# First attention layer: output product made once and kept, query and key levels moved to ScalarE

### What does this kernel compute?

```python
def _pot_scale(x):                      # a power of two, from the largest magnitude of the whole tensor
    m = jnp.maximum(jnp.max(jnp.abs(x)), 1e-08)
    return jnp.exp2(jnp.ceil(jnp.log2(m / INT8_MAX)))
def fq_floor(x):
    s = _pot_scale(x)
    return jnp.clip(jnp.floor(x / s), -128.0, INT8_MAX) * s
...
qkv = fq_floor(fq_floor(h) @ fq_round(w_qkv))
q, k, v = jnp.split(qkv, 3, axis=-1)
...
dots = fq_floor(jnp.einsum('bhnd,bhmd->bhnm', q, k) * temp)
attn = fq_floor(jax.nn.softmax(dots, axis=-1))
out = jnp.einsum('bhnm,bhmd->bhnd', attn, v)
out = out.transpose(0, 2, 1, 3).reshape(B, N, HEADS * DIM_HEAD)
out = fq_floor(fq_floor(out) @ fq_round(w_out))
...
x = _layernorm(x + out, axis=-1)
```

### Which lines change?

In `qd`, ScalarE makes the levels from PSUM (with scale and bias, the bias being a new column `low_...`), and VectorE casts them to bf16 behind the two score maxima of the round. In `ow`, ScalarE copies each chunk of the product from PSUM into the SBUF space of attention outputs already used, VectorE takes the maximum from the copy, and the rows of `x` are loaded beside it. In `yl` there is no product: ScalarE makes levels from the copy, two chunks ahead, VectorE adds a whole chunk with one instruction, and the rest is as before.

```diff
@@ absolute_scale
+                    ch.link(V.tensor_scalar(col("low_" + name), col("c_" + name), 0.5, -0.5, ALU.mult, ALU.add))
@@ stage qd, order of VectorE: products_first False, of TensorE: True
-                        if p + 1 < NPAIR:
+                        if p + 1 < NPAIR and products_first:
                             products_of((p + 1) * UN + i)
                         for b in range(i * NB // UN, (i + 1) * NB // UN):
                             dots_of(p, b)
+                        if p + 1 < NPAIR and not products_first:
+                            products_of((p + 1) * UN + i)
@@ stage qd, VectorE
-                        V.tensor_scalar(lv[:, m % 2, 0:hi - lo, :], psum[:, 2 * (m % 2):2 * (m % 2) + hi - lo, :], col("off_qkv"), col("c_qkv"),
-                                        ALU.add, ALU.mult).then_inc(lv_ready, 1)
+                        dve.wait_ge(lv_ready, m + 1)
+                        V.tensor_copy(qk[:, oc, lo * D:hi * D], lv[:, m % 2, 0:hi - lo, :].rearrange("p a n -> p (a n)")).then_inc(moved, 1)
@@ stage qd, ScalarE
-                        act.wait_ge(lv_ready, m + 1)
-                        S.copy(qk[:, oc, lo * D:hi * D], lv[:, m % 2, 0:hi - lo, :].rearrange("p a n -> p (a n)")).then_inc(moved, 1)
+                        act.wait_ge(mm_done, m + 1)
+                        if m >= 2:
+                            act.wait_ge(moved, m - 1)
+                        S.activation(lv[:, m % 2, 0:hi - lo, :], psum[:, 2 * (m % 2):2 * (m % 2) + hi - lo, :], ACT.Identity,
+                                     bias=col("low_qkv"), scale=col("c_qkv")).then_inc(lv_ready, 1)
@@ stage ow; x_chunk(c) is oT[:, 0:4, rows of c], y_chunk(c) is oT[:, 4:8, rows of c]
+                        sp.wait_ge(levelled, c + 1)
+                        sp.dma_start(x_chunk(c), rows_of_x(x_d, c)).then_inc(x_in, 16)
...
+                        act.wait_ge(mm_done, c + 1)
+                        S.copy(y_chunk(c), psum[:, c % 2 * LG:(c % 2 + 1) * LG, :]).then_inc(y_kept, 1)
...
-                        dve.wait_ge(mm_done, c + 1)
-                        V.tensor_reduce(part[:, c:c + 1], psum[:, c % 2 * LG:(c % 2 + 1) * LG, :], axis=AX.XY, op=ALU.max,
-                                        apply_absolute_value=True).then_inc(max_taken, 1)
+                        dve.wait_ge(y_kept, c + 1)
+                        V.tensor_reduce(part[:, c:c + 1], y_chunk(c), axis=AX.XY, op=ALU.max, apply_absolute_value=True)
@@ stage yl (product by TensorE and loads of x removed)
-                            V.tensor_scalar(ylv[:, t % LG, :], psum[:, t % 8, :], col("off_y"), col("c_y"), ALU.add, ALU.mult).then_inc(y_read, 1)
...
-                            done = V.scalar_tensor_tensor(X[:, t, :], ylv[:, t % LG, :], col("s_y"), X[:, t, :], ALU.mult, ALU.add)
+                        V.scalar_tensor_tensor(x_chunk(i), ylv[:, i % LEVELS_AHEAD, :, :], col("s_y"), x_chunk(i), ALU.mult, ALU.add).then_inc(added, 1)
...
+                        S.activation(ylv[:, i % LEVELS_AHEAD, :, :], y_chunk(i), ACT.Identity, bias=col("low_y"), scale=col("c_y")).then_inc(y_levelled, 1)
```

More of the change, by code:

```diff
@@ L579, in piece, with in_order @@
                 return p + (NPAIR if i >= len(PIECES) else 0), PIECES[i % len(PIECES)]
-            def in_order(products_of, dots_of):
+            def in_order(products_of, dots_of, products_first):
                 for m in range(UN):
@@ L617, in dots_of @@
                         last.then_inc(d_mm, 1)
-                    in_order(products_of, dots_of)
+                    in_order(products_of, dots_of, True)
                 @block.vector
@@ L623, in products_of @@
                         oc, (lo, hi) = piece(m)
-                        dve.wait_ge(mm_done, m + 1)
-                        if m >= 2:
-                            dve.wait_ge(moved, m - 1)
-                        V.tensor_scalar(lv[:, m % 2, 0:hi - lo, :], psum[:, 2 * (m % 2):2 * (m % 2) + hi - lo, :], col("off_qkv"), col("c_qkv"),
-                                        ALU.add, ALU.mult).then_inc(lv_ready, 1)
+                        dve.wait_ge(lv_ready, m + 1)
+                        V.tensor_copy(qk[:, oc, lo * D:hi * D], lv[:, m % 2, 0:hi - lo, :].rearrange("p a n -> p (a n)")).then_inc(moved, 1)
                     def dots_of(p, b):
@@ L637, in _ @@
                     dve.wait_ge(cleared, 1)
-                    in_order(products_of, dots_of)
+                    in_order(products_of, dots_of, False)
                 @block.scalar
@@ L1000, in decoder_kernel, with chunk_in_place, x_chunk, y_chunk @@
         absolute_scale("o", part[:, 0:IN1 // P], "out_raw")
-        oq = sb("out_levels_T", [P, IN1 // P, T], BF16, L1)
+        def chunk_in_place(c, first, count):
+            return oT[:, first:first + count, c * LG * P:(c + 1) * LG * P]
+        def x_chunk(c):
+            return chunk_in_place(c, 0, LG)
+        def y_chunk(c):
+            return chunk_in_place(c, LG, LG)
+        def rows_of_x(table, i):
+            return table.rearrange("(t p) d -> p t d", p=P)[:, i * LG:(i + 1) * LG, :]
         with ExitStack() as st:
+            oq = sb("out_levels_T", [P, IN1 // P, T], BF16, st)
             lv = sb("out_levels", [P, IN1 // P, LG * P], I16, st)
-            with phase("ow", "lv", "oq", "mm", "ym") as (block, (levelled, oq_ready, mm_done, max_taken)):
+            with phase("ow", "lv", "oq", "mm", "yk", "x") as (block, (levelled, oq_ready, mm_done, y_kept, x_in)):
+                @block.sync
+                def _(sp):
+                    for c in range(NCH1):
+                        sp.wait_ge(levelled, c + 1)
+                        sp.dma_start(x_chunk(c), rows_of_x(x_d, c)).then_inc(x_in, 16)
+                    sp.wait_ge(x_in, 16 * NCH1)
+                @block.scalar
+                def _(act):
+                    for c in range(NCH1):
+                        act.wait_ge(mm_done, c + 1)
+                        S.copy(y_chunk(c), psum[:, c % 2 * LG:(c % 2 + 1) * LG, :]).then_inc(y_kept, 1)
                 @block.vector
@@ L1026, in _ @@
                         if c >= 2:
-                            pe.wait_ge(max_taken, c - 1)
+                            pe.wait_ge(y_kept, c - 1)
                         for t in range(LG):
@@ L1033, in _ @@
                         last.then_inc(mm_done, 1)
-        OT.close()
         products("y_raw", [col("s_o"), col("s_wout")])
@@ L1038, in decoder_kernel @@
         with ExitStack() as st:
-            X = sb("x_rows", [P, TT, D], F32, st)
-            ylv = sb("y_levels", [P, LG, D], I16, st)
+            LEVELS_AHEAD = 2
+            ylv = sb("y_levels", [P, LEVELS_AHEAD, LG, D], I16, st)
             stat = sb("ln_stat", [P, TT, 8], F32, st)
             pieces = sb("ln_parts_of_rows", [P, TT, 6], F32, st)
-            with phase("yl", "mm", "yr", "ch", "var", "std", "rdy", "nrm", "o", *[f"x{i}" for i in range(NCH1)]) as (block, (
-                    mm_done, y_read, chs, var_done, std_done, scale_ready, normed, rows_out, *x_in)):
+            with phase("yl", "yl", "xy", "ch", "var", "std", "rdy", "nrm", "o") as (block, (
+                    y_levelled, added, chs, var_done, std_done, scale_ready, normed, rows_out)):
                 def chunk(i):
                     return slice(i * LG, (i + 1) * LG)
-                def rows_of_x(table, i):
-                    return table.rearrange("(t p) d -> p t d", p=P)[:, chunk(i), :]
                 @block.sync
@@ L1053, in _ @@
                     for i in range(NCH1):
-                        sp.dma_start(X[:, chunk(i), :], rows_of_x(x_d, i)).then_inc(x_in[i], 16)
-                    for i in range(NCH1):
                         sp.wait_ge(normed, i + 1)
-                        sp.dma_start(rows_of_x(x1_d, i), X[:, chunk(i), :]).then_inc(rows_out, 16)
+                        sp.dma_start(rows_of_x(x1_d, i), x_chunk(i)).then_inc(rows_out, 16)
                     sp.wait_ge(rows_out, 16 * NCH1)
[L1060 to L1068, removed]
                 @block.vector
@@ L1083, in _ @@
                     for i in range(NCH1):
-                        tiles = range(i * LG, (i + 1) * LG)
-                        for t in tiles:
-                            dve.wait_ge(mm_done, t + 1)
-                            V.tensor_scalar(ylv[:, t % LG, :], psum[:, t % 8, :], col("off_y"), col("c_y"), ALU.add, ALU.mult).then_inc(y_read, 1)
-                        dve.wait_ge(y_read, (i + 1) * LG)
-                        dve.wait_ge(x_in[i], 16)
-                        for t in tiles:
-                            done = V.scalar_tensor_tensor(X[:, t, :], ylv[:, t % LG, :], col("s_y"), X[:, t, :], ALU.mult, ALU.add)
+                        dve.wait_ge(y_levelled, i + 1)
+                        V.scalar_tensor_tensor(x_chunk(i), ylv[:, i % LEVELS_AHEAD, :, :], col("s_y"), x_chunk(i), ALU.mult, ALU.add).then_inc(added, 1)
+                        dve.wait_ge(added, i + 1)
+                        for t in range(LG):
```

(13 more changed lines are left out.)

### What did one profiled run look like?

The page is one execution under the profiler, slowest core; times in us unless marked ns, Lnnn a source line. Parts: engine busy times, 40 slices in busy tenths (PEclk is TensorE's granted clock), DMA queues, the critical chain, the costliest instruction groups (busy, mean ns, idle before and its releaser), DMA issues. The chain is left out here.

```text
span 4236.8 us, 76941 instructions
## 1 busy us (share of the span) xinstructions
PE 3414.0 (81%) x30914; PEld 2544.5 (60%) x30914; DVE 2515.7 (59%) x3831; ACT 1629.3 (38%) x3064; POOL 873.8 (21%) x710
## 2 busy tenths in 40 slices
PE   0787753269656999999999999959993399999994
PEld 0343331146325788888888888735552299999993
DVE  8669879979873555555555555537764133333333
ACT  2222269968122343343444344322221233333333
POOL 0000012200000443343443344320112311111110
PEclk9999775555687999999999999969996699999997
DMA  4500033333032000110100110031101433333325
GB/s 154 184 1 1 9 111 107 95 92 95 12 140 88 21 29 29 43 43 29 30 29 29 47 39 29 10 74 31 41 21 55 177 91 87 87 84 84 84 44 153
DMA packets 140175, 276.56 MB, mean 65 GB/s; under 512 B 43464, under 2 KB 43464, under 8 KB 135776
## 3 DMA queue, kind: packets, MB, share of 16 engines
q1 hardware_dynamic: 124208, 239.60, 18.0%
q0 software_dynamic: 14592, 30.44, 4.1%
q10 hardware_dynamic: 1072, 2.10, 0.2%
HBM read 158.02 MB, written 102.23 MB: 61 GB/s over the span
## 5 line engine op out<-in xcount | busy, mean ns | idle before, releaser
L1636 DVE TENSOR_REDUCE arena<-psum 112x4 f32<-112x1504 f32 x256 | 441.6, 1725 | 531.0 <-PE psum L1455 531.0
L1359 POOL TENSOR_TENSOR arena<-arena 125x896 f32<-125x896 f32 x128 | 269.8, 2108 | 830.6 <-ACT arena L1599 637.5
L1599 ACT ACTIVATE arena<-psum 125x1792 f32<-125x1792 f32 x192 | 320.3, 1668 | 160.7 <-PE psum L1469 160.7
L1367 POOL TENSOR_TENSOR arena<-arena 125x896 f32<-125x896 f32 x128 | 269.7, 2107 | 221.2 <-ACT arena L1599 216.2
L2389 POOL DMA_INDIRECT x_plus_h_rows<-arena x72 | 114.6, 1592 | 731.1 <-DVE arena L2560 726.7
L2550 DVE TENSOR_TENSOR gelu_T_rest<-arena,gelu_T_high 128x384 fp32r<-128x384 f32 (+1 forms) x192 | 104.7, 547 | 269.0 <-ACT gelu_T_high L2496 269.0
L2411 PE MATMUL psum<-tokens_T_high,w_high 128*128 128x384 f32 (+1 forms) x768 | 255.4, 333 | 1.6 <-DVE tokens_T_rest L2525 1.6
L2413 PE MATMUL psum<-tokens_T_high,w_rest 128*128 128x384 f32 (+1 forms) x768 | 254.8, 332 | 0.0
L2412 PE MATMUL psum<-tokens_T_rest,w_high 128*128 128x384 f32 (+1 forms) x768 | 254.5, 331 | 0.0
L821 ACT ACTIVATE arena<-arena,scales 112x224 bf16<-112x224 uint8 x512 | 239.7, 470 | 2.1
L760 PE MATMUL psum<-arena 64*112 64x224 bf16 x512 | 79.2, 410 | 191.3 <-DVE arena L780 178.6
(11 more groups left out here) (361 smaller groups left out, 8813.2 us busy)
## 6 DMA issues: line engine op xcount, KB each, us to landing
arena<-L_ffn_moe_w SPq DMA_DIRECT2D x16, 2048.0 KB, 10.8
arena<-ctx SPq DMA_DIRECT2D x16, 1500.0 KB
rows_by_slot<-arena SPq DMA_DIRECT2D x1, 18200.0 KB, 52.0
arena<-x SPq DMA_DIRECT2D x14, 1024.0 KB, 13.2
arena<-arena SPq DMA_DIRECT2D x16, 896.0 KB, 7.0
arena<-x_after_attn SPq DMA_DIRECT2D x32, 448.0 KB, 16.3
dots_ints<-arena SPq DMA_DIRECT2D x16, 784.0 KB, 4.8
arena<-dots_ints SPq DMA_DIRECT2D x16, 784.0 KB, 5.5
```

What stands on the lines that cost most here:

```text
L1359: G.tensor_tensor(some_exps[:, r, :, :], prob[:, t, :, 0:NS], prob[:, t, :, NS:2 * NS], ALU.add).then_inc(paired, 1)
L1367: G.tensor_tensor(some_exps[:, 0, :, :], some_exps[:, 0, :, :], prob[:, 1, :, s * NS:(s + 1) * NS], ALU.add).then_inc(paired, 1)
L1599: S.activation(prob[:, t, :, :], score_psum(MC, 2 * NS), ACT.Exp, scale=SCALE2).then_inc(exp_done, 1)
L1636: return V.tensor_reduce(rmx[:, i // 2, i % 2, :], score_psum(HALF, HC), axis=AX.X, op=ALU.max).then_inc(r_free, 1)
```

### What were the times without the change?

| | |
|---|---|
| time, median of 3 runs | 4235.66 us (4234.53 to 4238.19) |
| profiled execution: its own time | 4238.76 us |
| profiled execution: span in the trace | 4236.8 us |
| busy, TensorE / VectorE / ScalarE | 81% / 59% / 38% |
| `qd`: first levels (L627) to the start of the last score maximum (L634) | 293.7 to 510.3 us |
| `ow`: first level (L1015) to the start of the last maximum (L1009) | 1122.9 to 1177.2 us |
| `yl`: start of the first levels (L1087) to the start of the last normalised rows (L1110) | 1187.6 to 1263.6 us |

### What was predicted before the run?

The prediction took VectorE to bound two stages of the first layer, query and key making and normalisation. Savings of 40 (32 + 8) and 27 us, less 6 and 1, gave 60 us less: 4176 us, range 4155 to 4200 (8 in 10).

### What happened to the run time?

Run time went down by 1.6%.

The changed kernel takes 4168.1 us, median of 4 runs (4162.5 to 4173.15), against 4236.92 us (4234.53 to 4238.72) for the kernel before: ratio 0.9838, 95% interval 0.9821 to 0.9855, or 68.8 us less.

The account below looks back on a forecast made before the run.

Parts of the forecast that it names:

- The bound: Query and key stage: VectorE bounds it, a full round of two score reductions and one level operation taking about 3.25 us.
- The price of the cast: Query and key stage: VectorE's 16-bit cast of 1,024 elements takes 0.37 us, scaled from 1.23 us for 4,096.
- the length of the new round: Query and key stage: after the change VectorE needs 2.5 us a round, TensorE with two score products of 0.33 each 2.6.
- the work term: Query and key stage: 42 full rounds save about 0.65 us each, 14 short ones about 0.35, together 32 us.
- The term for the dips of the clock: Query and key stage: the 3.17 us product after a short round comes half as often or costs less, 8 us saved.
- The normalisation: Normalisation stage: levels leaving VectorE save 21 us over seven chunks, first-product waits and one wide addition 6 more: 27 us.
- The price in the output stage: Output-product stage: ScalarE's copy, about 2.1 us, ahead of the reduction costs 0.7 us on five chunks, 2 at the end: 6 us.
- the two output terms: Output product and normalisation: 27 us saved in normalisation, 6 us paid in the output-product stage.
- 1 us for the scale column: The extra scale column costs 1 us.
- The way to a slower kernel: Both product stages: TensorE at 1.2 GHz adds about 16 and 35 us against 27 won, 4260 us; chance of slower 0.03.

### Why was the prediction right, and which term was too small?

**Main cause.** The stage that makes query and key levels was bounded by VectorE, and the change took 42.3 us of work from it by giving the long pass over PSUM to ScalarE; 8.3 us of idle time went with it. From first to last score maximum the stage fell from 201.3 to 150.7 us, and this part of the change alone made the kernel 47.7 us faster; it took both of its halves, the exchange of engines and the new order. The rest, 20.4 us as measured alone, comes from the output product that is kept and not made again, with its levels on ScalarE. 4176 us were forecast and 4168.1 measured.

**The bound was named rightly, and the order was part of the gain.** It was said that VectorE bounds the stage and that its rounds would shrink. From the first score maximum to the last level or cast, VectorE was busy for 171.8 of 184.0 us before and for 129.5 of 133.4 after. The prediction didn't ask what the order is worth: with the exchange of engines alone, the cast still ahead of the maxima, the kernel took 4236.18 us against 4238.87, no faster than before, and with the order alone 4244.09. With the exchange alone VectorE waited 40.8 us of that stretch for ScalarE's levels, where 12.2 us had been idle before, in the execution that was traced, the fastest of ten, in which 14.1 us of the gain were left; why the median kept none of it stays open. A cast needs the product and the levels of its own round, 1.90 and 1.20 us. Ahead of the round's maxima it has only those of one round, 2.09 us, beside that chain, and waits; behind them it has those of two, and the levels are ready 1.13 us before it starts.

**The price of the cast held.** It was scaled from a wider cast to 0.37 us; its record is 0.42 long, and 0.35 us after its start the next maxima begin. The Trainium skill, in "VectorE: DVE Perf Modes", section "Why PSUM operands drop a tier", says that any operand in PSUM limits VectorE to a lower mode, and a 32-bit one to the plain rate. The trace agrees: levels of 1,024 32-bit elements a partition took 1.34 us from PSUM, and the same operation on 4,096 in SBUF, in the output stage, 2.41 us, less than half as long for each element.

**The step that failed is the length of the new round**, and with it the forecast of 32 us from less work in this stage. It was put at 2.6 us, by TensorE: 1.90, the length of a product's record, and 0.33 for each of two score products, a figure that no row shown with it gives. Full rounds measured 2.35 to 2.39 us. Records of one engine overlap: the two score products start 1.83 us after the product, not 1.90, and the next product starts 0.56 us after them, not 0.66, so TensorE repeats every 2.39. VectorE's records add up to 2.51 us and repeat every 2.35. The round before had been taken rightly from starts (3.25), the round after from added terms; so a full round was to save 0.65 us and saved about 0.9, and the work term came out as 32 us and measured 42.3.

**The term for the dips of the clock met its number in part by luck.** It was 8 us, on the ground that slow products would come half as often or cost less, and idle time fell by 8.3. But no slow product is left up to the last cast, mean granted clock 1.00 after 0.90, which frees all of the some 12 us that VectorE had waited behind eleven of them. Some 3 us of that went to waits that the prediction didn't have: six times the first maxima of a new pair of heads come 0.50 us late, because that pair's last cast now stands behind the maxima.

**The normalisation was forecast at 27 us and gave 28.7.** Seven times 2.96 us of levels left VectorE, 20.7; one wide addition of 2.35 us replaces four of together 2.74, 2.7 in seven chunks; and the waits for the first chunk's levels are 2.6 us for ScalarE in place of 7.5 for TensorE, 4.9. These sum to 28.3; they are read from the two traces, and no run separates them. ScalarE stayed under VectorE's 6.34 us a chunk, as was said.

**The price in the output stage was forecast at 6 us and was 5.0.** The mechanism was the forecast one: the copy of 1.86 us delays the maximum and so the next levels, and TensorE stops for 0.95 us three times; the last maximum ends behind a copy. Put behind the maximum, the copy leaves the stage at 54.4 us, as before the change, against 59.3. So the two output terms and 1 us for the scale column, 20 net, met the 20.4 measured with that part alone. The column's own price was not measured by a run; its four instructions last 0.15 us each.

**The way to a slower kernel didn't come:** TensorE at its 1.2 GHz level through both product stages. The granted clock was 1.00 from the first score maximum to the last cast and 0.94 in the output stage (0.93 before). By its own figures this way was priced too low: seven output chunks of 13.7 us make 95.9, some 45 us more than the 50.6 that all seven take when nothing stops TensorE, and 35 were forecast.

### What carries over to other kernels?

Moving work from a busy engine pays in full only where what stays there has its input ready: place the rest behind work of the same engine that is at least as long as the new producer's chain (here two rounds of maxima, 4.2 us, against 3.1 of product and levels; one round's 2.09 was too short). Price a loop by the distances of starts, before and after alike; summed record lengths of overlapping instructions overstate it. Where data are both measured and kept, let the pass on the bounding chain go first and the copy behind it, which here brought the stage from 59.3 to 54.4 us.

### What was not expected of the hardware?

TensorE's clock differed with how the programs of two other engines were arranged, though its own work was the same. In the query and key stage before, eleven products behind short rounds took 3.17 us in place of 1.90, at a mean granted clock of 0.90; with the order alone changed, ten took 3.36 to 3.55 us, again at 0.90; with the exchange of engines alone, such products took up to 3.51 us, at 0.95; with both, none was slow, and the clock was 1.00 up to the last cast. The Trainium skill, in "TensorE: Matmul & The Clock Gate", section "A second HAM failure mode: psum-queue depth-cycling", tells of a kernel whose short stops between groups of matmuls let the clock alternate between its two levels; the rows here agree as far as stops for VectorE, of 0.6 to 1.3 us, precede the slow products. But stops of 0.60 us also precede products of 1.90 us, so the rows don't show what makes the clock fall.

The kernel with the exchange alone spread over 27 us in ten runs (4221.93 to 4248.98), the one with the copy behind the maximum over 3.4 us in four. The mean granted clock over an execution fell in step with its time: among those ten from 0.881 in the fastest to 0.874 in the slowest, while the other four had 0.876 or 0.877. So the spread goes with the clock; in which stage it arises was not shown, as only one execution of each is in a trace.
